# Quantised x tiles made from a feature-major copy of x instead of by transposes, with loads, casts and the last output piece moved

**Trace summary.** One profiled execution on the slowest core, in us unless ns is written; L12 is line 12 of the kernel. 1 busy time (PEld: TensorE's weight loads), 2 busy tenths in 40 slices (PEclk: granted clock), 3 DMA queues, 4 the chain that ended last, 5 costly groups with the idle time before them and its releaser, 6 DMA issues.

```text
span 625.0 us, 12581 instructions; the slowest of 8 cores (620.7 to 625.0 us)
## 1 busy us (share of the span) xinstructions
PE 592.1 (95%) x3453; PEld 310.3 (50%) x3520; DVE 362.1 (58%) x774; ACT 296.4 (47%) x806; POOL 198.9 (32%) x349
## 2 busy tenths in 40 slices
PE   1889999999999999999999999999999999999996
PEld 0444555555555555555555555555544444444443
DVE  6766675666666766666766676556644343433421
ACT  2465666566665655655565556555632222222200
POOL 2333343333333333333342333323221222222123
PEclk9999999999999999999999999999999999999999
DMA  8994421364433442452533443376712232322212
GB/s 233 318 194 110 134 72 52 72 140 114 100 85 71 99 114 74 89 115 65 123 86 85 97 123 85 121 114 103 179 45 84 85 119 83 97 91 93 76 51 84
DMA packets 24433, 66.83 MB, mean 107 GB/s; under 512 B 3120, under 2 KB 3376, under 8 KB 23984
## 3 DMA queue, kind: packets, MB, share of 16 engines
q1 hardware_dynamic: 19088, 50.80, 26.9%
q0 software_dynamic: 5136, 15.21, 14.9%
q10 hardware_dynamic: 144, 0.03, 0.0%
HBM read 64.45 MB, written 8.39 MB: 117 GB/s over the span
## 4 chain that ended last, share of the span: by engine, by line
PE 88%; DMA 5%; DVE 2%; issue 2%; ACT 1%; POOL 1%; SPq 1%; POOLq 0%; DVEq 0%; ACTq 0%
PE psP L944 31%; PE psO L1139 18%; PE psP L941 16%; PE psP L1050 9%; PE psT L904 6%; DMA zt_r<-x_tm 3%; PE psO L1004 2%; PE psO L1000 2%; PE psS L1025 2%; DMA sw_r<-qk_r 1%; PE psC L975 1%; PE psP L959 1%; PE psO L959 1%; ACT xn_r L753 0%; DVE bst L472 0%
## 5 line engine op out<-in xcount | busy, mean ns | idle before, releaser
L944 PE MATMUL psP<-wt_r,xn_r 128*128 128x512 bf16 x959 | 229.6, 379 | 1.9
L944 PEld LDWEIGHTS psP<-wt_r,xn_r 128*128 128x128 bf16 x992 | 91.8, 98 | 89.6 <-issue 0.5
L941 PE MATMUL psP<-xn_r,wt_r 128*128 128x512 bf16 x497 | 121.9, 385 | 2.2 <-ACT xn_r L753 1.2
L397 POOL TENSOR_TENSOR ep<-ep 128x1 f32<-128x1 f32 x128 | 42.5, 332 | 228.7 <-DVE ep L512 228.6
L1139 PE MATMUL psO<-xn_r,zt_r 128*128 128x512 bf16 x497 | 112.0, 379 | 0.8
L786 ACT CAST vt<-psP 128x256 bf16<-128x256 f32 x126 | 46.9, 372 | 88.9 <-PE psP L944 85.8
L399 POOL TENSOR_TENSOR ep<-ep,sm 128x1 f32<-128x1 f32 x128 | 82.7, 646 | 19.3 <-POOL ep L397 1.4
L521 DVE SCALAR_TENSOR_TENSOR zs<-psO,ep,gs 128x256 bf16<-128x256 f32 x128 | 61.6, 482 | 36.5 <-POOL ep L399 35.4
L493 DVE TENSOR_TENSOR scb<-psC,msk 128x128 bf16<-128x128 f32 x128 | 36.7, 287 | 77.1 <-PE psC L975 76.8
L452 POOL TENSOR_TENSOR wt_r<-sw_r,wt_r 128x512 f32<-128x512 f32 x32 | 40.4, 1263 | 124.6 <-DVE sw_r L740 124.6
L1139 PEld LDWEIGHTS psO<-xn_r,zt_r 128*128 128x128 bf16 x512 | 49.5, 98 | 57.3
(11 more groups left out here) (77 smaller groups left out, 667.0 us busy)
## 6 DMA issues: line engine op xcount, KB each, us to landing
zt_r<-x_tm SPq DMA_DIRECT2D x16, 512.0 KB, 7.0
sw_r<-qk_r SPq DMA_DIRECT2D x64, 128.0 KB, 2.3
xs<-x_tm SPq DMA_DIRECT2D x16, 512.0 KB, 3.6
wt_r<-x_tm SPq DMA_DIRECT2D x16, 512.0 KB, 3.8
out<-wt_r SPq DMA_DIRECT2D x32, 256.0 KB, 2.0
wt_r<-wvg POOLq DMA_DIRECT2D x14, 512.0 KB, 5.4
xs<-rhsT SPq DMA_DIRECT2D x8, 512.0 KB, 3.7
xn_r<-wo POOLq DMA_DIRECT2D x4, 1024.0 KB, 11.8
```

Of the source, the lines that this page charges most:

```text
L397: step(g.tensor_tensor(ycl[:, c:c + 1], wcl[:, c:c + 1], ssq[:, c:c + 1], ALU.add))
L941: ins = t.matmul(b[:, 0:512], wqk[h % 2][:, c, 128 * k:128 * k + 128], xnT[:, tg, c, :], start=(c == 0), stop=(c == NC - 1))
L944: ins = t.matmul(b[:, 0:512], xnT[:, tg, c, 128 * (k - 2):128 * (k - 2) + 128], wvg[h % 2][:, c, :], start=(c == 0), stop=(c == NC - 1))
```

**Timings so far.**

- time, median of 3: 626.34 us (625.36 to 626.97)
- profiled execution: 626.74 us, span 625.0 us
- TensorE busy (matmul): 592.1 us, 95%
- VectorE busy: 362.1 us, 58%
- ScalarE busy: 296.4 us, 47%
- GpSimd busy: 198.9 us, 32%
- TensorE's share of the chain that ended last: 88%
- granted TensorE clock, mean: 0.998
- moved by DMA: 66.83 MB, 107 GB/s

**Computes.**

```python
import jax, jax.numpy as jnp
# x: (8, 2048, 1024) f32; wq, wk: 1024x1024; wv, wg: 1024x2048; wo: 2048x1024; rhs: 1024x1024
xn = layernorm(x)
# retention over 8 heads (key 128, value 256 wide), rope on q and k, causal decay mask
q = xn @ wq; k = xn @ wk * 128 ** -0.5; v = xn @ wv; g = xn @ wg
qk = einsum('bhik,bhjk->bhij', rope(q), rope(k)) * mask
qk = qk / clip(abs(qk.sum(-1, keepdims=True)), 1.0, None)
o = einsum('bhij,bhjd->bihd', qk, v)
o = o * rsqrt(mean(o * o, axis=-1, keepdims=True) + 1e-5)
s = (silu(g) * o.reshape(b, 2048, 2048)) @ wo
# the other branch: int8 by token and by output column
ls = max(abs(xn), axis=2) / 127; rs = max(abs(rhs), axis=0) / 127
f = (round(xn / ls) @ round(rhs / rs)) * ls * rs
out = x + s * silu(f)
```

**Modification.** The host passes a second copy of x, in which each tile of 128 tokens has its features on partitions. VectorE multiplies such a tile by a row of token scales, subtracts a row of shifts and rounds it; the product then reads it directly. The rows are made by writing the per-token columns to DRAM and reading them back to all partitions. The weight scales take the same way in place of a matmul with ones and a diagonal. The residual tiles have four buffers instead of six. Some early x loads are issued a unit sooner, a weight cast stands ahead of a normalisation and of a copy, the loads of the output weights wait for the swap, and the last output half is done in two pieces of 256 columns, the second added by VectorE.

```diff
-NXF = 6
+NXF = 4
...
-    uses += [("q", 0), ("k", NU - 1), ("q", 1), ("z", NU - 2), ("q", 2), ("q", 3), ("z", NU - 1)]
-    uses += [("q", i) for i in range(4, NT)]
-    return uses
+    return uses + [("k", NU - 1), ("z", NU - 2), ("z", NU - 1)]
...
+    xf = [wt_r[:, o:o + 4096].bitcast(F32) for o in (0, 4096, 12288, 16384)]
+    qrow = [wt_r[:, o:o + 4096].bitcast(F32).rearrange("p (k t) -> p k t", k=2) for o in (8192, 20480)]
+    q_buf = [b[:, 1024 * k:1024 * k + 1024] for b in (qt, stg) for k in range(2)]
...
+    def x_features(s, i):
+        if i >= 2:
+            s.wait_ge(s_qn, i - 1)
+        s.dma_start(out=xs[:, 1024 * (i % 2):1024 * (i % 2) + 1024], in_=d_xf[i]).then_inc(s_xT[i % 2], 16)
+    def token_rows(s, g):
+        if g >= 2:
+            s.wait_ge(s_qn, 4 * (g - 1))
+        s.dma_start(out=qrow[g % 2].rearrange("p k (i t) -> p k i t", i=4),
+                    in_=d_qr[:, 4 * g:4 * g + 4, :].unsqueeze(0).to_broadcast([128, 2, 4, 128])
+                    ).then_inc(s_qri[g % 2], 16)
...
-                x_loads(s, range(8, 10))
+                x_loads(s, range(8, 12))
             if u == 1:
-                x_loads(s, range(10, 12))
-                s.dma_start(out=idf, in_=d_id).then_inc(s_idf, 16)
-            if u == 2:
                 s.wait_ge(s_cA, 2)
                 s.wait_ge(s_cD, 3)
-                x_loads(s, range(12, 14))
+                x_loads(s, range(12, 13))
+            if u == 2:
+                x_loads(s, range(13, 14))
...
+            if u == R0 + NC:
+                s.wait_ge(s_side, NC)
+                s.dma_start(out=d_rsc.rearrange("n p -> p n"), in_=rsc,
+                            allow_slow_non_contiguous=True).then_inc(s_rsc[0], 16)
+            if u == R0 + NC + 1:
+                s.wait_ge(s_rsc[0], 16)
+                s.dma_start(out=rsb.rearrange("p (n r) -> p n r", n=NC),
+                            in_=d_rsc.unsqueeze(0).to_broadcast([128, NC, 128])).then_inc(s_rsc[1], 16)
+            if u == R0 + NC + NT:
+                s.wait_ge(s_side, NC + NT)
+                for i in range(2):
+                    x_features(s, i)
+                s.wait_ge(s_rows, 1)
+                for k, col in enumerate((s3, ms)):
+                    s.dma_start(out=d_qr[k].rearrange("i p -> p i"), in_=col,
+                                allow_slow_non_contiguous=True).then_inc(s_qro, 16)
+                s.wait_ge(s_qro, 32)
                 s.wait_ge(s_fill, 6 * 28)
-                for i in range(3):
-                    s.dma_start(out=xf[:, i, :], in_=d_x[128 * i:128 * i + 128, :]).then_inc(s_xf[i], 16)
+                token_rows(s, 0)
+            if u == NU - 1:
+                x_features(s, 2)
...
+        token_rows(s, 1)
+        for i in range(NXF):
+            s.dma_start(out=xf[i], in_=d_x[128 * i:128 * i + 128, :]).then_inc(s_xf[i], 16)
+        for i in range(3, 6):
+            x_features(s, i)
...
+            if i + 6 < NT:
+                x_features(s, i + 6)
+            if i in (1, 5):
+                token_rows(s, 2 + i // 4)
...
+        s.dma_start(out=d_out[128 * i:128 * i + 128, 512:768], in_=xf[i % NXF][:, 512:768]).then_inc(s_outl, 16)
+        s.wait_ge(s_last, 1)
+        s.dma_start(out=d_out[128 * i:128 * i + 128, 768:1024], in_=xf[i % NXF][:, 768:1024]).then_inc(s_outl, 16)
         s.wait_ge(s_out[0], 32 * (NT // 2))
-        s.wait_ge(s_out[1], 32 * (NT // 2))
+        s.wait_ge(s_out[1], 32 * (NT // 2) - 16)
+        s.wait_ge(s_outl, 32)
...
+            if NU - 3 <= u < NU:
+                g.wait_ge(s_fill, 6 * u)
+                g.wait_ge(s_swp[u % 2], 32 * (u // 2 + 1))
+                out_weights(u - (NU - 3))
...
+        def q_tile(i):
+            return xs[:, 1024 * (i % 2):1024 * (i % 2) + 1024].rearrange("p (c t) -> p c t", c=NC)
+        def q_row(i, k):
+            o = 128 * (i % 4)
+            return qrow[i // 4 % 2][:, k, o:o + 128].unsqueeze(1).to_broadcast([128, NC, 128])
+        def q_scale(i):
+            v.wait_ge(s_xT[i % 2], 16 * (i // 2 + 1))
+            v.wait_ge(s_qri[i // 4 % 2], 16 * (i // 8 + 1))
+            step(v.tensor_tensor(q_tile(i), q_tile(i), q_row(i, 0), ALU.mult))
+        def q_shift(i):
+            v.wait_ge(s_v, nv[0])
+            step(v.tensor_tensor(q_tile(i), q_tile(i), q_row(i, 1), ALU.subtract))
+        def q_round(i):
+            if i >= 4:
+                v.wait_ge(s_fF, 2 * (i - 4) + 2)
+            elif i >= 2:
+                v.wait_ge(s_tF, T_AT[("r", NC - 1)] + 1)
+            v.wait_ge(s_v, nv[0])
+            v.tensor_scalar(q_buf[i % 4], xs[:, 1024 * (i % 2):1024 * (i % 2) + 1024], MAGIC, MAGIC,
+                            ALU.add, ALU.subtract).then_inc(s_qn, 1)
         def quantise(i):
-            v.wait_ge(s_xf[i % NXF], 16 * (i // NXF + 1))
-            v.wait_ge(s_v, nv[0])
-            if i:
-                v.wait_ge(s_qn, i)
-            step(v.tensor_scalar(xs[:, 0:1024], xf[:, i % NXF, :], s3[:, i:i + 1], ms[:, i:i + 1],
-                                 ALU.mult, ALU.subtract))
-            dst = staging_free("q", i)
-            v.wait_ge(s_v, nv[0])
-            v.tensor_scalar(dst, xs[:, 0:1024], MAGIC, MAGIC, ALU.add, ALU.subtract).then_inc(s_qn, 1)
-        def ffn_drain(i):
-            for hf in range(2):
+            q_scale(i)
+            q_shift(i)
+            q_round(i)
...
-        normalise(7)
         v.wait_ge(s_wf[2], 16)
         v.tensor_copy(wvg[0][:, 6:8, :], wvg_f[:, 3072:4096].rearrange("p (c f) -> p c f", c=2)
                       ).then_inc(s_cD, 1)
+        normalise(7)
...
                 stats(xn[0])
+            if u == NU:
+                q_scale(2)
...
+            if u == X0 + NT:
+                row_scales()
+            if u == NU:
+                q_shift(2)
             floor(4 * a)
             if u < NU:
                 rope_cos(u)
             if u == NU:
-                v.wait_ge(s_bD, 2)
-                ffn_drain(0)
+                v.wait_ge(s_rsc[1], 16)
+                ffn_drain(0, (0,))
...
+                ffn_drain(0, (1,))
+                q_round(2)
...
+                q_scale(u - (NU - 2))
             mask(4 * a + 3)
             ztile(4 * a + 1)
             side_third(u)
-            if len(xn) > 1:
-                stats(xn[1])
+            if NU - 2 <= u < NU:
+                q_shift(u - (NU - 2))
+                q_round(u - (NU - 2))
...
-            if u == R0 + NC:
-                diagonals(0)
-            if u == R0 + NC + 1:
-                diagonals(1)
-            if u == NU - 2:
-                quantise(0)
-            if u == NU - 1:
-                quantise(1)
             if u == NU:
                 quantise(3)
...
+                if hf == 0 and i + 4 < NT:
+                    quantise(i + 4)
             if i + 3 < NT:
                 ffn_drain(i + 3)
-            if i + 4 < NT:
-                quantise(i + 4)
+        i = NT - 1
+        v.wait_ge(s_wF, 2 * NT + 1)
+        v.tensor_tensor(gt[:, 1, 256:512], ps_o[2 * NT % 3][:, 0:256],
+                        g2[:, i % 4, 768:1024], ALU.mult).then_inc(s_gt, 1)
+        v.wait_ge(s_gt, 2 * NT + 1)
+        v.wait_ge(s_xf[i % NXF], 16 * (i // NXF + 1))
+        xh = xf[i % NXF][:, 768:1024]
+        v.tensor_tensor(xh, gt[:, 1, 256:512], xh, ALU.add).then_inc(s_last, 1)
...
-        def q_tile(i):
-            if i >= 2:
-                s.wait_ge(s_fF, 2 * (i - 2) + 2)
-            empty_psT(("q", i), qt[:, 1024 * (i % 2):1024 * (i % 2) + 1024], ps_t[:, 0:1024])
...
-        x_tile(6)
         s.wait_ge(s_wf[2], 16)
         s.copy(wvg[0][:, 4:6, :], wvg_f[:, 2048:3072].rearrange("p (c f) -> p c f", c=2)
                ).then_inc(s_cA, 1)
+        x_tile(6)
...
-        def scale_rows(g):
-            t.wait_ge(s_dia, g + 1)
-            t.wait_ge(s_cM, 4 * (R0 + NC + g) + 4)
-            for k in range(4):
-                ins = t.matmul(ps_c[:, 128 * k:128 * k + 128], ones, dia[:, 128 * k:128 * k + 128],
-                               start=True, stop=True)
-            ins.then_inc(s_bF, 1)
         def ffn(i, hf):
             if hf == 0:
-                t.wait_ge(s_tA, T_ACT[("q", i)])
+                t.wait_ge(s_qn, i + 1)
             if i:
                 t.wait_ge(s_fD, 2 * (i - 1) + hf + 1)
             for c in range(NC):
-                ins = t.matmul(ps_p[hf][:, 0:512], qt[:, 1024 * (i % 2) + 128 * c:1024 * (i % 2) + 128 * c + 128],
+                ins = t.matmul(ps_p[hf][:, 0:512], q_buf[i % 4][:, 128 * c:128 * c + 128],
                                rq[:, 1024 * c + 512 * hf:1024 * c + 512 * hf + 512],
                                start=(c == 0), stop=(c == NC - 1))
             ins.then_inc(s_fF, 1)
-        def q_tile(i):
-            t.wait_ge(s_qn, i + 1)
-            staged("q", i)
...
-                elif hf == 1 and i + 3 < NT:
-                    q_tile(i + 3)
+                w = 512 if n < 2 * NT - 1 else 256
...
+        t.wait_ge(s_gt, 2 * NT - 2)
```

(138 more changed lines are left out.)

24 lines of the change are left out of this document (removed).

**Effect.** The kernel now needs 9.0% more time.

The changed kernel takes 682.7 us (679.8 to 684.4, 4 runs) where the kernel before takes 625.9 us in the same comparison: a ratio of 1.090, 95% interval 1.086 to 1.094, so 9% slower. The forecast was 617 us.

A forecast was written before the change was run, and what follows sets the result against it. TensorE was taken to set the time between the warm-up and the last transfers. From 626.3 us, savings of 13.6 us and a 4 us charge for the seam's loads gave 616.7, predicted as 617 us, range 611 to 622.5.

The forecast's parts named there:

- strongest way to the other side: 4,096 four-byte scale writes hold SyncE's queue, swaps and rope come late, seam loads cost 12 us; ends at 628; slower 0.06.
- SyncE's queue being held: Token scale writes hold the SyncE queue, so half swaps of units 30 and 31, and the rope, come late.
- 4 us for feature-major tile 3: At the seam, 4 MB ahead or beside take about 18 us, so the tile lands near 459; 4 us charged.
- The transposes: 128 transposes of sixteen q tiles leave TensorE, 0.45 us per batch of eight: 7.2 us saved.
- the 2.2 us forecast: Seam between last projection and output stage: waits for ScalarE's copy and VectorE's first quantise shrink, 2.2 us saved.
- 1.0 forecast: At the end, halving the last half tile and adding its second part on VectorE saves 1.0 us.
- The 2.2 us of scale matmuls: Sixteen float32 passes that spread the weight scales leave TensorE, saving 2.2 us.
- the 1 us of warm-up: Earlier x loads and the earlier weight cast may fill about 1 us of idle in the warm-up.

**Why the prediction was wrong.**

The forecast was 617 us, faster by 9 us; the kernel took 682.7 us where the kernel before took 625.9 us. The main cause is how the token scales and the weight scales travel to DRAM: one column of SBUF to one row of DRAM, so that each 4-byte value is a piece of its own. The 4,096 pieces of the token scales and shifts took 43.95 us to land, in which VectorE, SyncE and then TensorE stood still; TensorE waited 39.6 us at one stroke. With the same bytes written as 64-byte pieces the write took 3.83 us and the kernel 652.4 us, and with the 1,024 pieces of the weight scales made whole too, 641.6 us. The two writes are thus about 41 of the 57 us.

**The step that failed.** The prediction's sum held no term for the writes. It named them only in its strongest way to the other side, as something that delays the swaps of units 30 and 31, and priced that together with dearer loads at the seam so that the time would be 628 us. In that 628 the loads take 8 us more than in the sum, so about 3.3 us are left for the writes, where they cost about 41 us. The mechanism was named; its size was taken from nothing, for no row of the kernel before has such a transfer. The weight scales' write was not priced at all. As an estimate from the landing time, 43.95 us for 4,096 pieces is about 11 ns each over all engines. Whether it is the number of the pieces or their 4 bytes that costs is not shown: the runs went from 4,096 pieces of 4 bytes to 256 of 64 bytes and from 1,024 of 4 bytes to 128 of 32 bytes, and so changed both.

The Trainium skill, DMA: Bandwidth & Descriptors, section Specifications, gives 512 B as the least transfer for line rate and says that below it the engine reads, modifies and writes. The landing times agree in direction; but 64-byte pieces lie below that bound as well and cost 3.83 us where sixteen times as many of 4 bytes cost 43.95 us, so the bound alone does not give the cost.

**Where the delay sits.** The prediction thought of SyncE's queue being held, so that the half swaps come late. In the changed kernel another path came first: VectorE stopped for 40.6 us at its first quantise, since the rows made from the writes were not there, and the masked scores that TensorE needs stand behind that quantise. SyncE's wait for the writes is not needed for the loss. A kernel that wrote the rows it needs in whole pieces and sent the 4,096 pieces to a scratch tensor, with nobody waiting, still took 671.5 us, 29.9 more than without them. There the queue was held as the prediction had it: SyncE stood 29.85 us in issuing the second half of the pieces, and the swap behind them took 15.08 us to land. But a 512 KB broadcast issued before the pieces took 34.4 us and 1 MB of output weights from GpSimd's queue 35.8 us, so the pieces occupy the DMA engines and not SyncE's queue alone. The Trainium skill, DMA: Bandwidth & Descriptors, section Issuing engines are not separate DMA queues, says that transfers of all issuing engines run on the same 16 engines and interleave; the weights' 35.8 us agree (median of the kernel before: 11.8 us). One stretch stays open: in the changed kernel the profile shows no DMA packet from 452 us on, and the write counts as landed only at 458.9 us.

**The loads at the seam.** The prediction charged 4 us for feature-major tile 3, which should land within 18 us behind and beside 4 MB; at the 2.6 MB in 13 us from which it started, that would have been 20 us. The tile landed 25.75 us after its issue and 28.4 us after the first load of the seam. TensorE waited 5.8 us for the z tile that VectorE owed behind it, and 7.8 us for the last output weights, a wait the prediction did not see. It had taken the loads of the output weights as they stood before; the change puts each behind two GpSimd factors of its unit and a wait for the unit's swap, and the last two, 1 MB each, go out 4.4 us apart (484.56 and 488.98 us) where they had been 12.6 us apart (429.44 and 442.02 us). So 2 MB of weights stood at the seam where the prediction counted 1 MB. Sending tile 3 first removed its wait and gave 6.6 us. Sending the four residual tiles last gave 2.2 us more, to 632.8 us. The first broadcast of token rows costs too: even with whole-piece writes it took 13 to 15 us to land beside 1 MB of x tiles and 1 MB of weights, and TensorE lost 5 us; the prediction had no term for that either. What remains of the weights' wait, 7.9 us on the slowest core and 2.0 us on the fastest of one execution, is not settled: an edit that took out the wait for the swap, meant to bring one weight load forward, left the last two 4.5 us apart, since the factors still stood ahead of it.

**The clock.** After each of the four added waits TensorE's granted clock is low while it works again. Stretches of 5 us of the changed kernel (start and end; length; TensorE, weight load, VectorE, ScalarE, GpSimd busy with instruction counts; clock; DMA share; GB/s):

```profile
425.00:430.00 5.00, 5.00 (x29) 2.48 (x27) 1.82 (x5) 2.60 (x10) 1.79 (x4) 1.00 0.72 11
430.00:435.00 5.00, 0.06 (x1) 0.00 (x0) 0.00 (x0) 0.66 (x2) 0.00 (x0) 0.94 0.77 8
435.00:440.00 5.00, 0.00 (x0) 0.00 (x0) 0.00 (x0) 0.00 (x0) 0.00 (x0) 0.50 0.77 60
...
470.00:475.00 5.00, 4.78 (x19) 2.43 (x19) 3.68 (x6) 2.07 (x6) 1.73 (x3) 0.50 0.51 76
475.00:480.00 5.00, 5.00 (x29) 2.54 (x28) 1.73 (x5) 2.11 (x7) 0.74 (x2) 0.96 0.74 138
```

In the busy stretch from 470 us it does 19 matmuls where one at full clock does 29: 0.50 is 1.2 GHz, 1.00 is 2.4 GHz. This is why TensorE's busy time rose by 1.3 us though 9.4 us of work had gone (7.2 and 2.2 us): nearly 11 us are half-clock time, an estimate from those three numbers. The prediction priced waits at their length alone. In the warm-up the row reads 1.00 throughout, yet eight transposes take 1.01 us there and 0.45 us later, in both kernels, so it does not tell of the start.

**What was right.** The transposes came off as counted: a tile of the tail takes 10.36 us instead of 10.81 us, 0.45 us each, 7.2 us for sixteen. TensorE's two waits at the seam, 1.1 us each, for ScalarE's copy and for VectorE's quantise, are gone, the 2.2 us forecast. From TensorE's last matmul to the end it takes 3.4 us (676.67 to 680.1) instead of 4.7 us (620.32 to 625.0), 1.3 us for 1.0 forecast. The 2.2 us of scale matmuls and the 1 us of warm-up show only in part: with whole-piece writes the swap of unit 29 is issued at 406.24 us, on the same core 1.2 us earlier than the 407.42 us of before, where 3.2 us had been forecast. One core of the kernel with all loads reordered, undisturbed by the clock (1.000), ends after 616.9 us where that core took 620.7 us in the profiled execution before, though it still holds waits of 2.8 and 2.0 us that were not there. So the saving exists and is smaller than what the transfers that buy it cost: the fastest form run here (632.8 us) is still 1.0% slower than the kernel before (626.8 us), and it only times the transfers, for its scales come back in the wrong order. No run puts the other parts of the change back alone (the earlier x loads, the casts, the four residual buffers), so what they give or cost is not known.

**What to carry to other kernels.**

Look at the pieces of a transfer before its bytes: a column of SBUF written across a row of DRAM is one piece for each value, and 16 KB of it stopped the kernel for 40 us where the same bytes in 64-byte pieces landed in 3.83 us. Work taken off the bounding engine is gained only if what replaces it lands before its reader comes; list each new transfer with what is in flight beside it, and each load whose issue the change delays. Charge a long wait of TensorE at its length plus the half-clock time behind it.

**What the runs showed that was not expected.**

Four-byte pieces slow even a transfer issued ahead of them in the same queue: the 512 KB broadcast took 34.4 us with them behind it and 14.64 us without.

VectorE's second pass over a q tile, the subtraction of two SBUF tensors, takes 1.21 us for the first four tiles and 2.10 us for the other twelve, though it has the shape of the first pass, which always takes 1.2 us. Only the twelve have GpSimd's addition of the residual beside them, and that addition then takes 2.05 instead of 1.28 us. The first pass meets the same addition and is not drawn out: of two that meet, the one that began later is the longer. The timelines of VectorE and of GpSimd in the tail of the changed kernel (start us, us, engine, line, operation):

```profile
608.41 1.22 DVE L679 TENSOR_TENSOR xs<-xs,wt_r 128x1024 f32<-128x1024 f32 x1
609.73 2.10 DVE L683 TENSOR_TENSOR xs<-xs,wt_r 128x1024 f32<-128x1024 f32 x1
```

```profile
603.01 1.28 POOL L507 TENSOR_TENSOR wt_r<-sw_r,wt_r 128x512 f32<-128x512 f32 x1 [2.62 <-DVE sw_r L805]
608.70 2.05 POOL L507 TENSOR_TENSOR wt_r<-sw_r,wt_r 128x512 f32<-128x512 f32 x1 [4.41 <-DVE sw_r L805]
```

The Trainium skill, GPSIMD Engine Reference, section Specifications, has GpSimd's SBUF interfaces shared with VectorE, with contention when a VectorE instruction has two SBUF inputs; both engines' longer times agree. It costs nothing here: in this tail TensorE has no wait behind either.
